# Attention and mixture-of-experts kernel: key, value and query projections as 64-row halves side by side, new bank order, maxima moved

### Which function is being tuned?

```python
xn = layernorm(x)                                  # x: 2048 x 128
q, k, v = split(xn @ w_qkv.T)                      # 16 heads of 64
q = q * cos + rotate_half(q) * sin + fenc          # the same for k
attn = softmax(q @ k.T * 64 ** -0.5)
out = (attn @ v) @ w_out.T + b_out
y = sum_e combine[:, e] * (silu(xn @ w_gate.T) @ w_down[e].T)    # 8 experts, 2 for each row
result = x + out + y
```

### What does the change do?

- From turn 3 on, an odd turn that has a key chunk and one value group of the first three makes them together. `ka` makes the products of rows 0 to 63 of the keys and of rows 64 to 127 of the values in alternation, and `kk` makes the other halves, once a semaphore (`half_done`) says that the first are done. The maxima's products stand between the two; in a turned turn they stand first, ahead of the scores, and `ka` comes ahead of the transposed maxima. `ka` has the waits that `kk` had.
- Queries are made in such turns in halves as well, around the scores (`qa`, S, `qr`), in two ring banks at once. The transposed maxima take two banks (`mr`, `mq`) and two copies.
- In even turns 8 to 38 the maxima's products stand behind O and everything else, where they stood between the scores and O.
- A ring bank is given by the order in which what it holds is read, no longer in rotation.

```diff
-FIRST_VALUES_AT = (0, 0, 0, 1, 1, 3, 3, 5)
+FIRST_VALUES_AT = (0, 0, 0, 1, 1, 3, 5, 7)
+JOINT_FROM, JOINT_GROUPS = 3, (0, 1, 2)
+MAXIMA_LATE_UNTIL = 40
...
+        if t >= JOINT_FROM and t % 2 and joint_values(full.get(t, [])):
+            plan[t] = side_by_side(t, rows[t], cols.get(t, []), full[t], early)
+        elif t % 2 == 0 and TURNS <= t < MAXIMA_LATE_UNTIL:
+            plan[t] = [ev for ev in plan[t] if ev not in maxima] + maxima
...
+def side_by_side(t, rows, cols, full, early):
...
+    for ev in queries:
+        at = row.index(("S", t))
+        row[at:at + 1] = [("qa", ev[1]), ("S", t), ("qr", ev[1]), ev]
+    start = ("ka", *keys[1:], *values[1:])
+    if turned:
+        row = maxima + row + cols + [start, ("mr", turned[0][1]), turned[0]]
+    else:
+        row = row + [start] + maxima + cols
+    return row + rest + [keys, values]
...
+def ring_places():
+
+    place, prior = {}, {}
+    held = [None] * RING_SLOTS
+    for ev in ring_order():
+        at = min(range(RING_SLOTS), key=lambda i: (-1 if held[i] is None else EVENTS.index(held[i]), i))
+        place[ev], prior[ev] = at, held[at]
+        held[at] = ev
+    return place, prior
...
+            def keys_and_values(p, c, first):
...
+                of_keys, of_values = ROWS if first else ROWS[::-1]
+                high, low = wh[p % 2], wl[p % 2]
+                for j in range(V_BLOCKS[g]):
...
+                    for n, (w, x_k, x_v, u) in enumerate(((high, xh, xh, wvh), (high, xl, xh, wvl), (low, xh, xl, wvh))):
+                        start, stop = first and n == 0 and j == 0, not first and n == 2
+                        if first:
+                            mm(to_k, w[of_keys, w_k], x_k[of_keys, at], start, stop)
+                        last_v = mm(to_v, x_v[of_values, b], u[of_values, w_v], start, stop)
...
+                elif kind == "ka":
...
+                    wait_place(("v", g, s))
+                    if c == 0:
+                        pe.wait_ge(wl_done, p + 1)
+                    wait_low(pe, n - 2)
...
+                    keys_and_values(p, c, True)
+                elif kind == "kk" and ev[1:] in JOINT:
+                    pe.wait_ge(half_done, 1 + HALVES.index(("ka", *ev[1:], *JOINT[ev[1:]][1:])))
+                    keys_and_values(ev[1], ev[2], False)
...
+                elif kind == "qa":
+                    wait_place(("qp", ev[1]))
+                    wait_place(("qr", ev[1]))
+                    pe.wait_ge(wl_done, ev[1] + 1)
+                    query_halves(ev[1], True)
```

More of the change, by code:

```diff
@@ L52 @@
 READER = {"xt": "act", "rk": "dve", "hd": "dve", "qp": "dve", "fe": "act", "mx": "dve", "mq": "turn",
-          "v": "act", "ct": "dve", "ex": "dve", "den": "dve", "pj": "dve"}
+          "mr": "turn", "qr": "dve", "v": "act", "ct": "dve", "ex": "dve", "den": "dve", "pj": "dve"}
 RING_SLOTS = 3
@@ L196, in make_plan, with joint_values @@
         plan[t] = rows.get(t, []) + cols.get(t, []) + full.get(t, [])
-    return plan
+        if t >= JOINT_FROM and t % 2 and joint_values(full.get(t, [])):
+            plan[t] = side_by_side(t, rows[t], cols.get(t, []), full[t], early)
+        elif t % 2 == 0 and TURNS <= t < MAXIMA_LATE_UNTIL:
+            plan[t] = [ev for ev in plan[t] if ev not in maxima] + maxima
+    return plan
+def joint_values(full):
+    found = [ev for ev in full if ev[0] == "v" and ev[1] in JOINT_GROUPS]
+    return found[0] if len(found) == 1 and any(ev[0] == "kk" for ev in full) else None
+def side_by_side(t, rows, cols, full, early):
+    values = joint_values(full)
+    keys = next(ev for ev in full if ev[0] == "kk")
+    turned = [ev for ev in full if ev[0] == "mq"]
+    queries = [ev for ev in full if ev[0] == "qp"]
+    rest = [ev for ev in full if ev[0] not in ("v", "kk", "mq", "qp")]
+    maxima = [ev for ev in rows if ev[0] == "mx" and ev not in early]
+    row = [ev for ev in rows if ev not in maxima]
+    for ev in queries:
[7 more added lines that the diff above has]
+    return row + rest + [keys, values]
 PLAN = make_plan()
@@ L219, with ring_order @@
 FILL = {ev: n for n, ev in enumerate(FILLS)}
-RING = [ev for ev in EVENTS if in_ring(ev)]
-PLACE = {ev: n for n, ev in enumerate(RING)}
+JOINT = {ev[1:3]: ("v", *ev[3:5]) for ev in EVENTS if ev[0] == "ka"}
+HALVES = [ev for ev in EVENTS if ev[0] in ("ka", "qa")]
+HALVED = {ev[1] for ev in EVENTS if ev[0] == "qa"}
+TURNED_BY_HALVES = {ev[1] for ev in EVENTS if ev[0] == "mr"}
+def ring_order():
+    out = []
+    for ev in EVENTS:
+        if ev[0] == "ka":
+            out.append(JOINT[ev[1:3]])
+        elif ev[0] == "qa":
+            out += [("qp", ev[1]), ("qr", ev[1])]
+        elif in_ring(ev) and ev not in out:
+            out.append(ev)
+    return out
+def ring_places():
[6 more added lines that the diff above has]
+    return place, prior
+PLACE, PRIOR = ring_places()
 def is_full(ev):
@@ L314, in block_kernel @@
         wh_done, wl_done, wvh_done, wvl_done = sem("wh_done"), sem("wl_done"), sem("wvh_done"), sem("wvl_done")
-        filled = sem("ring_filled")
+        filled, half_done = sem("ring_filled"), sem("half_done")
         emptied = {"low": sem("ring_read_low"), "dve": sem("ring_read_dve"), "act": sem("ring_read_act"), "turn": sem("ring_read_turn")}
@@ L330, in slot @@
         def slot(ev):
-            return scores_at[:, ev[1] % 2, :] if ev[0] == "xt" else ring[PLACE[ev] % RING_SLOTS]
+            return scores_at[:, ev[1] % 2, :] if ev[0] == "xt" else ring[PLACE[ev]]
         def wait_low(eng, n):
@@ L503, in values, with wait_place @@
                 last.then_inc(values_done, 1)
+            def wait_place(ev):
+                if PRIOR[ev] is not None:
+                    wait_read(pe, PRIOR[ev])
+            def keys_and_values(p, c, first):
+                _, g, s = JOINT[p, c]
+                k, to = k_banks[(CHUNKS * p + c) % 2], slot(JOINT[p, c])
+                w_k, w_v = slice(P * K, P * (K + 1)), slice(GROUP * P * g, GROUP * P * (g + 1))
+                of_keys, of_values = ROWS if first else ROWS[::-1]
+                high, low = wh[p % 2], wl[p % 2]
+                for j in range(V_BLOCKS[g]):
+                    to_k, to_v = (t[:, OWN * j:OWN * (j + 1)] for t in (k, to))
+                    at = slice(CHUNK * c + OWN * j, CHUNK * c + OWN * (j + 1))
+                    b = slice(P * (V_BLOCKS[g] * s + j), P * (V_BLOCKS[g] * s + j + 1))
+                    for n, (w, x_k, x_v, u) in enumerate(((high, xh, xh, wvh), (high, xl, xh, wvl), (low, xh, xl, wvh))):
[3 more added lines that the diff above has]
+                        last_v = mm(to_v, x_v[of_values, b], u[of_values, w_v], start, stop)
+                        if first:
+                            last = last_v
+                        else:
+                            last_k = mm(to_k, w[of_keys, w_k], x_k[of_keys, at], start, stop)
+                if first:
+                    last.then_inc(half_done, 1)
+                else:
+                    last_v.then_inc(filled, 1)
+                    last_k.then_inc(k_filled, 1)
@@ new lines, in query_halves @@
+            def query_halves(p, first):
+                to, to_turned = slot(("qp", p)), slot(("qr", p))
+                upper, lower = ((to, Q), (to_turned, RQ)) if first else ((to_turned, RQ), (to, Q))
+                high, low = wh[p % 2], wl[p % 2]
+                for n, (w, part) in enumerate(((high, xh), (high, xl), (low, xh))):
+                    for row, (o, f) in zip(ROWS, (upper, lower)):
+                        last = mm(o[:, 0:OWN], w[row, P * f:P * (f + 1)], part[row, 0:OWN], first and n == 0, not first and n == 2)
+                        if not first and n == 2:
+                            last.then_inc(filled, 1)
+                if first:
+                    last.then_inc(half_done, 1)
@@ L518, in fill @@
                 if in_ring(ev):
[L519 to L523, removed]
+                    if (kind == "mx" and ev[4] == 0 or kind == "pj" and ev[2] == 0):
+                        wait_place((*ev[:-1], 1))
+                    wait_place(ev)
                 if ev == ("xt", 0):
@@ L632, in _ @@
                 elif kind == "dn":
-                    wait_read(pe, RING[PLACE[("den", PAIRS - 1)] - RING_SLOTS])
+                    wait_place(("den", PAIRS - 1))
                     folded_sums(PAIRS - 1, slot(("den", PAIRS - 1)), False)
+                elif kind == "ka":
+                    _, p, c, g, s = ev
+                    n = CHUNKS * p + c
+                    wait_place(("v", g, s))
+                    if c == 0:
+                        pe.wait_ge(wl_done, p + 1)
+                    wait_low(pe, n - 2)
+                    if g == 0:
+                        pe.wait_ge(wvl_done, 1)
+                        wait_read(pe, ("xt", s // 2))
+                    keys_and_values(p, c, True)
+                elif kind == "kk" and ev[1:] in JOINT:
+                    pe.wait_ge(half_done, 1 + HALVES.index(("ka", *ev[1:], *JOINT[ev[1:]][1:])))
```

(34 more changed lines are left out.)

### What does the profiler show before the change?

How to read it: one execution, slowest core, us unless ns; L and a number is a source line. 1 busy time by engine, 2 the same in 40 slices (tenths; PEclk the granted TensorE clock), 3 DMA queues, 4 the chain that set the end, 5 groups by cost and what they waited for, 6 DMA issues and landing times.

```text
span 276.5 us, 6258 instructions; the slowest of 8 cores (271.8 to 276.5 us)
## 1 busy us (share of the span) xinstructions
PE 257.0 (93%) x2369; PEld 190.2 (69%) x2369; DVE 214.7 (78%) x425; ACT 138.2 (50%) x252; POOL 175.2 (63%) x118
## 2 busy tenths in 40 slices
PE   7299888899899999999999999999999999899994
PEld 7275546677578767876787678777776776577463
DVE  0778586798887898789878987898779878569472
ACT  2257557454446455545554555455556454555121
POOL 0204503468859985998599859985898677633810
PEclk9779999999999999999999999999999999999999
DMA  5996003511221121113111221122111115000000
GB/s 128 281 276 223 7 1 80 155 29 34 68 58 33 31 76 43 36 29 72 44 36 34 70 50 28 40 66 49 30 40 38 42 42 172 20 0 2 0 4 19
DMA packets 10573, 17.20 MB, mean 62 GB/s; under 512 B 2502, under 2 KB 4264, under 8 KB 10288
## 3 DMA queue, kind: packets, MB, share of 16 engines
q1 hardware_dynamic: 10544, 16.81, 23.6%
HBM read 9.33 MB, written 0.13 MB: 34 GB/s over the span
## 4 chain that ended last, share of the span: by engine, by line
PE 72%; DVE 15%; issue 5%; DMA 4%; ACT 2%; SPq 1%; DVEq 0%; ACTq 0%
PE ring L451 21%; PE scores_at L451 21%; PE oT L451 20%; PE k_bank L451 9%; DVE mparts L944 5%; DMA probs<-in_x 2%; DMA k_turn<-k_sin 2%; DVE k_bank L924 1%; DVE kl L930 1%; SPq L427 1%; DVE cos L837 1%; DVE probs L821 1%; DVE k_sin L911 1%; ACT v L764 1%; DVE k_bank L912 0%
## 5 line engine op out<-in xcount | busy, mean ns | idle before, releaser
L367 POOL TENSOR_TENSOR sums<-sums,probs 128x1024 f32<-128x1024 f32 x45 | 107.2, 2383 | 26.3 <-ACT probs L678 23.8
L944 DVE TENSOR_REDUCE mparts<-ring 128x1 f32<-128x512 f32 x128 | 82.2, 684 | 25.0 <-PE ring L451 24.4
L678 ACT ACTIVATE probs<-scores_at 128x1024 f32<-128x1024 f32 x64 | 66.1, 1033 | 57.4 <-PE scores_at L451 57.4
L451 PE MATMUL oT<-probs,v 128*64 128x256 f32 x512 | 62.5, 385 | 0.0
L451 PEld LDWEIGHTS oT<-probs,v 128*64 128x64 f32 x512 | 33.8, 136 | 21.0 <-issue 6.6
L451 PE MATMUL scores_at<-qh,kh 64*128 64x256 f32 x256 | 41.9, 322 | 0.8 <-ACT mq L756 0.5
L451 PE MATMUL scores_at<-qh,kl 64*128 64x256 f32 x256 | 36.4, 279 | 0.0
L451 PE MATMUL scores_at<-ql,kh 64*128 64x256 f32 x256 | 36.3, 278 | 0.0
L451 PE MATMUL scores_at<-mq,share 64*128 64x256 f32 x256 | 36.1, 277 | 0.0
L451 PEld LDWEIGHTS scores_at<-qh,kh 64*128 64x128 f32 x256 | 24.3, 184 | 14.6 <-issue 12.0
L738 ACT CAST kh<-k_bank 128x512 fp32r<-128x512 f32 x32 | 18.9, 591 | 28.1 <-DVE k_bank L924 23.5
(11 more groups left out here) (131 smaller groups left out, 427.7 us busy)
## 6 DMA issues: line engine op xcount, KB each, us to landing
k_turn<-k_sin SPq DMA_DIRECT2D x112, 64.0 KB, 2.1
w_raw<-in_w SPq DMA_DIRECT2D x6, 192.0 KB, 2.7
probs<-in_x SPq DMA_DIRECT2D x4, 256.0 KB, 6.6
cos<-in_cos SPq DMA_DIRECT2D x4, 256.0 KB, 10.7
sin<-in_sin SPq DMA_DIRECT2D x4, 256.0 KB, 11.5
swapped<-in_swapped SPq DMA_DIRECT2D x1, 1024.0 KB, 14.8
swapped<-in_wd SPq DMA_DIRECT2D x1, 1024.0 KB, 5.0
probs<-in_four SPq DMA_DIRECT2D x4, 196.0 KB
```

What stands on the lines that cost most here:

```text
L367: eng.tensor_tensor(to, to if n > 1 else old, new, ALU.add).then_inc(summed, 1)
L451: return pe.matmul(o, l, r, start=start, stop=stop, skip_group_check=True)
L678: act.activation(probs[:, t % SLOTS, :, :, :].rearrange("p a b c -> p (a b c)"), scores_at[:, :, :].rearrange("p a b -> p (a b)"), ACT.Exp ...
L944: dve.tensor_reduce(mparts[:, OWN_BLOCKS * h + i_q, c:c + 1], to[:, :], AX.X, ALU.max).then_inc(emptied["dve"], 1)
```

### How long did it take before?

| | |
|---|---|
| time, median of 3 (lowest to highest) | 278.48 us (276.68 to 279.75) |
| profiled execution: its own time, its span | 278.31 us, 276.5 us |
| spans of the 8 cores | 271.8 to 276.5 us |
| TensorE busy, VectorE, GpSimd, ScalarE | 257.0 us (93%), 214.7 (78%), 175.2 (63%), 138.2 (50%) |
| from 75 to 100 us: TensorE busy, VectorE busy, granted clock | 25.00 us, 21.58 us, 1.00 |
| chain that ended last | TensorE 72%, VectorE 15%, issue 5%, DMA 4% |
| even turn and turned turn of one pair, first scores to next first scores | 94.42 to 101.51 us |
| plain even and odd turn, first scores to next first scores | 101.51 to 107.73 us |

### Faster or slower?

Run time went up by 8.4%.

The changed kernel takes 301.8 us (median of 4 runs, 300.13 to 303.25) against 278.91 us of the kernel before, measured beside it. The ratio is 1.0838, with a 95% interval of 1.073 to 1.0945: about 8% slower. The cores' spans in the profiled execution are 291.5 to 300.4 us (271.8 to 276.5 before).

The account below looks back on a forecast made before the run. TensorE was taken to bound the kernel where the change acts, with VectorE close behind. Plain-turn switches -4.6, turned turns +7.6 and queries +4 gave +7 us, of which 4.5 was taken: 283 us, range 275.5 to 289.

Parts of the forecast that it names:

- Switches between 64-row and 128-row products: Joint turns 3 to 39: two switches saved per turn, 0.4 x 19 = 7.5 us, less about 1 us between halves.
- The turned turns: Turns 15, 23, 31, 39: ka waits for VectorE's kl, 8.8 us against 7.1, loses 1.7 x 4; with turn 7, 7.6 us.
- The query halves: Turns 13, 21, 29, 37: qa needs two banks, one still holding maxima just written; about 1 us each, 4 us.
- The projections: Output projections at the start of odd turns: the prediction had no term for a wait there.
- The clock: TensorE's granted clock: the prediction had no term for a fall of it.
- The halving: Whole sum: of +7 us only 4.5 was taken, as some of VectorE's delay may overlap.
- The first pair: Turns 0 to 7: of VectorE's delay, a loss of about 0.8 us in turn 7.
- The strongest case against: Turned and query turns: VectorE runs far enough ahead, stalls vanish, 6.5 us saved, 272 us; faster by over 1%: 0.17.

### Why was the prediction right on the direction and wrong on the size?

The forecast was slower, 283 us with 275.5 to 289; measured were 301.8 us. The direction and the mechanism, TensorE made to wait for VectorE, were right; the size was not: of 22.9 us between the medians it had 4.5.

The step that failed is the sum of what TensorE loses. It stopped at the turned turns and the query turns, put the wait of the output projections and the granted clock at nothing, and then took off 2.5 of its 7 us for an overlap. On core 0 the projections cost 4.5 us and the clock 6.7, and nothing overlapped: together 13.7 of the 17.6 us by which the 22.1 us measured there exceed the 4.5 forecast.

The main cause of the measured outcome is that the new order puts 64-row halves (`ka`) or the values' products (O) ahead of the maxima, so that VectorE, which does its reductions, the key sums and the residuals `kl` in one fixed order, gets and frees things later than TensorE needs them. At full clock a pair of heads takes 31.60 us where it took 27.82, which over the four pairs of turns 8 to 39 is 15.1 of 22.1 us on core 0. The halves with the maxima left in their place took 299.85 us, in waits for `kh` and `kl`; the moved maxima alone took 288.86 us, in waits for ring banks. Of those 299.85 us, full rows in the turned turns gave back 8.6 (291.29), and full rows in the query turns as well brought 283.49. With halves in nine plain turns left, just setting the odd turn's maxima ahead of them took the time to 278.36 us, where the kernel before stands. This last exchange shows the order as the cause in the plain turns; for the turned and query turns it is read from the rows of the waits.

- *Switches between 64-row and 128-row products, forecast to save 0.4 us per joint turn, less 1 us in all for a wait between the halves.* The price of the switches was right: at the boundaries of a plain joint turn the steps between starts became 0.39 us shorter in all. The wait was put too low: the boundary between the two halves costs 0.1 us in each turn (0.21 to the second pair of products, where 0.12 is usual), about 1.9 us in 19 turns. As 0.11 us of the saving falls into the next turn, and the moved maxima take 0.1 off one turn, two plain joint turns of a pair were 0.27 and 0.21 us shorter, and 0.17 and 0.21 where the maxima had stayed. The Trainium skill's page "TensorEngine Tiling (Array Packing)", in Tiling Modes, Key Properties, says that changing the tiling mode drains TensorE. The trace agrees in that a switch costs time, with 0.20 us from the last 128-row value product to the scores before and 0.11 from the last half after.
- *The turned turns, forecast at 8.8 us from the even scores to the next pair's, a loss of 1.7.* Right in mechanism and nearly in size: the two turns took 4.52 + 4.57 = 9.09 us, 2.0 more than before. VectorE's part was read well from the trace: 2.57 us of reductions against the 2.68 taken, then the join and `kl`. That `ka` had to stand until `kl` was there cost 1.57 us of idle TensorE.
- *The query halves, forecast at about 1 us of wait for a bank.* The wait was 1.08 us; the two turns lost 1.13 together, where forecast and saving would have given 0.6.
- *The projections.* Missed. The output projections of the pair before need two banks at the start of an odd turn, and one holds maxima written just before: 1.18 us of wait, 1.13 net, in every pair, 4.5 us in all. It is the same rule that was applied to the queries, and it was not asked of each other event that comes first in an odd turn. In the kernel with only the maxima moved it is there as well, 1.17 us.
- *The clock.* Missed, 6.7 us on core 0. The sum took every product at its full-clock length. Behind a turned turn's waits, 0.78 and 1.57 us in core 0's rows, the granted clock fell to 0.50, and from 75 to 205 us the eight cores have 0.95 to 0.97 in the mean. Of the 21 such falls between the first and the last turn on the eight cores of the profiled execution, 20 lie in turned turns; one, on core 0, lies in turn 11, behind the projections' wait of 1.18 us. Of two kernels with the maxima in their old place, the one with joined turned turns had 0.97 to 0.99 there, with all of its 14 falls in turned turns, and took 299.85 us; the one with full rows in those turns had 1.00 on all eight cores, in spite of waits of 0.94 and 1.24 us, and took 291.29 us, 8.6 less, more than the 5 us that the turns' own lengths give. The Trainium skill's page "TensorE: Matmul & The Clock Gate", in HAM oscillation — how this bites in real kernels, describes a kernel whose waits for DMA take TensorE back to the slow clock again and again. The trace agrees in part: here it is VectorE that is waited for, and the half clock follows one turned turn and not another. That the wait of 1.57 us and not something else in the joint turned turns brings the fall is argued from this; no run had the one without the other.
- *The halving.* The sum came to +7 us, and 4.5 of it was taken because some delay "may overlap". None did: the waits repeat to a few hundredths from pair to pair at full clock. The discount had no row behind it.
- *The first pair.* Of losses there only turn 7 was counted, 0.8 us. On core 0 turns 0 to 7 took 1.58 us more (1.6 to 3.3 on the other cores), 1 us of it in turn 7 (4.48 us against 3.50). Turns 4 and 6 lost 1.57 and 1.40 us, for the maxima there wait for `kh` (0.94 and 1.24 us); turn 3, from which a group of values was moved away, gave back 1.14, and turn 2, where a wait of 0.71 us for a bank vanished, 0.78.

The strongest case against, that VectorE would run far enough ahead, had its answer in the profile before: VectorE was busy 21.58 of 25 us, and 25.0 us of its idle time in the whole span stood ahead of the reductions, nearly all (24.4) in waits for ring products, most of them the maxima's, which the change puts off.

### What carries over to other kernels?

When a consumer that is nearly as busy as the producer works through its queue in a fixed order, the producer's order is a schedule for both: put first what the consumer needs first, and price each exchange by what the consumer does behind it, not by what the producer saves. After a move, list every event that now comes right behind the moved one and ask of each which bank or tile it takes; a rule found for one of them holds for all. A new wait of TensorE of a microsecond or more is priced with the clock that may be lost behind it as well: here that was 6.7 us next to 15.1 us of longer turns.

### What did the runs show of the hardware that was not expected?

- In turns 8 to 39 of the changed kernel the granted clock fell to 0.50 again and again although no idle stretch of TensorE on core 0 was over 1.57 us; around turn 15 TensorE was busy 1.64 of 4 us (101 to 105 us). From 75 to 205 us all eight cores have 0.95 to 0.97.
- The clock also fell behind a single wait of 1.18 us, but seldom. The kernel with only the maxima moved stands still for 1.18 and 0.78 us in each pair, 15 us apart, and seven of its cores have 1.00 from 75 to 205 us; on the eighth, core 1, the clock fell once, in turn 27, right behind the wait that ended at 140.50 us:

```profile
140.50 0.71 PE L453 MATMUL ring<-wo,o_raw 64*128 64x128 f32 x8 [1.18 <-DVE mparts L946]
...
139.00:142.00 3.00, 1.82 (x24) 0.95 0.12 27
142.00:145.00 3.00, 3.00 (x15) 0.50 0.00 0
```

- Which pair loses its clock differs by core: pair 24 to 31 takes 31.60 us on core 0 and 34.4 on core 1, pair 8 to 15 takes 32.95 and 31.59. Without the fall the same pair agrees between cores within a few hundredths.
